# K of four tiles ahead of V, transfers in order of need, output weights in the first stage, eviction first in each slot, and an early gelu table

### Which function is being tuned?

```python
h = layernorm(x)
q, k, v = split(h @ Wqkv + bqkv, 3)
q = q / norm(q);  k = k / norm(k)
kv = sum over rows of (k * v)                 # one row of 1024
x = x + (q * kv) @ Wout + bout
h = layernorm(x) * g1 + b1l
h = gelu(h @ ternary(w1).T + b1)              # 1024 -> 4096
h = layernorm(h) * g2 + b2l
x = x + h @ ternary(w2).T + b2                # 4096 -> 1024
# ternary(w) = clip(round(w / mean|w|), -1, 1) * mean|w|
```

### What was edited?

Seven things change. K is computed for tiles 0 to 3 before V of any tile, into a buffer kb4 with room for four; this buffer shares space with memory not in use at that time. The x tiles 2 to 7 are issued behind certain pieces of the K and V weights, and the feed-forward weight pieces start when the last V weight has landed; so all 84 pieces go over steps 4 to 31, three to a step, where before they went over steps 0 to 31, three and then two to a step. The K and V biases come as one row, which TensorE multiplies with ones into PSUM and ScalarE copies out, where before one transfer wrote them to 128 partitions. Six of eight pieces of the output weights load at step 20 of the first stage, two after it. In a slot of the second stage ScalarE evicts the query chunk first and takes the standard deviation, the store and the normalization of the tile before behind it, and VectorE moves the z eviction ahead of the reciprocal of the deviation. The query norms go into the attention product, ahead of its last eighth. In the third stage ScalarE runs a gelu of one element at the end of each group but the last. The ternary w1 buffer moves in memory; the hunks that only move buffers are left out below, but for the new one.

```diff
+NQ1 = 20
+NK = 4
...
+    with nc.sbuf_tensor("kb4", [128, 4 * D], F32) as kb4:
+        pass
...
+    with nc.sbuf_tensor("brow", [1, 2 * D], F32) as brow:
+        pass
...
@@ -178,8 +188,8 @@
     vwl = [S(f"vwl{i}") for i in range(8)]
-    wql = S("wql"); wol = S("wol")
-    idl = S("idl"); coll = S("coll"); bkvl = S("bkvl"); boutl = S("boutl")
+    wql = S("wql"); wol = [S(f"wol{i}") for i in range(2)]
+    idl = S("idl"); coll = S("coll"); bkl = S("bkl"); bkm = S("bkm"); bkd = S("bkd"); boutl = S("boutl")
     b2l = S("b2l"); sell = S("sell")
@@ -197,14 +207,13 @@
 
-    NQ1 = 20
     wseq = [("m1", i) for i in range(32)] + [("m2", i) for i in range(18)]
...
     NW = len(wseq)
-    wstep = [j for j in range(NT) for _ in range(3 if j < NW - 2 * NT else 2)]
+    wstep = [j for j in range(NK, NT) for _ in range(3)]
     assert len(wstep) == NW
@@ -277,6 +286,14 @@
 
+
+    kv_order = ([(j, 0) for j in range(NK)] + [(j, 1) for j in range(NK)]
+                + [(j, v) for j in range(NK, NT) for v in range(2)])
+    kv_pos = {x: i for i, x in enumerate(kv_order)}
+
+    def kbuf(j):
+        return kb4[:, j * D:(j + 1) * D] if j < NK else kb[:, :]
+
     z1T3 = z1T[:, :].rearrange("p (c t) -> p c t", c=8)
@@ -336,12 +359,16 @@
                                              in_=wqkv_d[c * 128:(c + 1) * 128, 0:D]), 16)
+                if j == 20:
+                    for c in range(6):
+                        wol[0].inc(gp.dma_start(out=wout[:, c * D:(c + 1) * D],
+                                                in_=wout_d[c * 128:(c + 1) * 128, :]), 16)
             accumulate(NT - 1)
...
             gp.wait_ge(acd.h, NT + 1)
-            for c in range(8):
-                wol.inc(gp.dma_start(out=wout[:, c * D:(c + 1) * D],
-                                     in_=wout_d[c * 128:(c + 1) * 128, :]), 16)
+            for c in range(6, 8):
+                wol[1].inc(gp.dma_start(out=wout[:, c * D:(c + 1) * D],
+                                        in_=wout_d[c * 128:(c + 1) * 128, :]), 16)
 
@@ -398,7 +425,9 @@
             idl.inc(sc.dma_start(out=identb[:, :], in_=ident_d.ap()), 16)
+            bkl.inc(sc.dma_start(out=brow[:, :], in_=bkv_d), 16)
             coll.inc(sc.dma_start(out=cols[:, :], in_=cols_d), 16)
+
             def ln_std(n, tile_scale, tile_bias):
@@ -440,29 +469,36 @@
                 ks = kst[:, (j % 4) * 3:(j % 4 + 1) * 3]
-                sc.wait_ge(kve.h, 2 * j + 1)
-                sc.activation(out=jk[:, :], in_=kb[:, :], func=AF.Square,
+                sc.wait_ge(kve.h, kv_pos[j, 0] + 1)
+                sc.activation(out=jk[:, :], in_=kbuf(j), func=AF.Square,
                               accum_out=ks[:, 0:1])
...
             sc.wait_ge(cini.h, 1)
-            for n in range(3):
+            for n in range(2):
                 ln_std(n, 1.0, cst[:, 0:1])
-            sc.wait_ge(kwl[7].h, 16)
-            bkvl.inc(sc.dma_start(out=bkvb[:, :], in_=bkv_d.broadcast_to([128, 2 * D])), 16)
-            for i in range(4):
-                load_w(i)
-            for n in range(3):
                 h1_norm(n)
+            sc.wait_ge(bkm.h, 1)
+            for v in range(2):
+                bkd.inc(sc.activation(out=bkvb[:, v * D:(v + 1) * D], in_=kvps[v + 1][:, :],
+                                      func=AF.Identity, bias=cst[:, 2:3]))
+            ln_std(2, 1.0, cst[:, 0:1])
+            h1_norm(2)
             for j in range(NT):
-                consume(of_step[j][0])
+                mine = of_step[j]
+                if j == NK:
+                    sc.wait_ge(vwl[7].h, 16)
+                    for i in range(4):
+                        load_w(i)
+                if mine:
+                    consume(mine[0])
                 if j + 3 < NT:
...
                     h1_norm(j + 3)
-                for i in of_step[j][1:]:
+                for i in mine[1:]:
                     consume(i)
@@ -530,19 +566,24 @@
                 if t >= 1:
+                    ln_std(NT + t - 1, 1.0 + EPS, cst[:, 1:2])
+                    store_x2(t - 1)
+                for h in halves[t][:1]:
+                    round2(h)
+                if t >= 1:
                     z1_norm(t - 1)
-                for h in halves[t][:2]:
-                    round2(h)
                 if i == 0:
...
                                           in_=mis[:, 16:20], func=AF.Sqrt))
+                for h in halves[t][1:2]:
+                    round2(h)
                 if s + 1 < NG:
...
                     round2(h)
-                ln_std(NT + t, 1.0 + EPS, cst[:, 1:2])
-                store_x2(t)
+            ln_std(2 * NT - 1, 1.0 + EPS, cst[:, 1:2])
+            store_x2(NT - 1)
             z1_norm(NT - 1)
@@ -573,6 +614,10 @@
                 sd2.inc(sc.activation(out=sv[:, 16:20], in_=sv[:, 12:16], func=AF.Sqrt))
+                if g + 1 < NG:
+                    sc.drain()
+                    sc.activation(out=kst[:, 0:1], in_=cst[:, 2:3], func=AF.Gelu,
+                                  bias=cst[:, 2:3])
 
@@ -588,9 +633,11 @@
             def kv_mm(j, v):
-                idx = 2 * j + v
+                idx = kv_pos[j, v]
                 if v == 0:
                     te.wait_ge(hev.h, j + 1)
+                if 1 <= idx < 3:
+                    te.wait_ge(bkd.h, idx)
                 if idx >= 3:
@@ -608,8 +655,17 @@
             transposes(0)
+            te.wait_ge(bkl.h, 16)
+            for k in range(4):
+                mm = te.matmul(out=kvps[1 + k // 2][:, (k % 2) * 512:(k % 2 + 1) * 512],
+                               lhsT=onesf[0:1, :], rhs=brow[0:1, k * 512:(k + 1) * 512],
+                               start=True, stop=True)
+            bkm.inc(mm)
             transposes(1)
             for j in range(NT):
+                if j == NK:
+                    for u in range(NK):
+                        kv_mm(u, 1)
                 kv_mm(j, 0)
@@ -621,7 +677,8 @@
                                       start=True, stop=True))
-                kv_mm(j, 1)
+                if j >= NK:
+                    kv_mm(j, 1)
 
@@ -666,10 +723,18 @@
 
+            def query_norms(s):
+                te.wait_ge(nad.h, 8 * s + 8)
+                for k in range(4):
+                    mm = te.matmul(out=mis[:, 16 + k:17 + k],
+                                   lhsT=nacc[:, k * 128:(k + 1) * 128],
+                                   rhs=onesf[:, 0:1], start=True, stop=True)
+                qnm.inc(mm)
+
             def attn(s, i):
...
                 if t == 0:
-                    te.wait_ge(wol.h, 16 * 8)
+                    te.wait_ge(wol[0].h, 16 * 6)
                 if t >= 2:
@@ -677,6 +742,10 @@
                         te.wait_ge(qrd.h, 8 * s + c + 1)
+                    if t == 0 and c == 6:
+                        te.wait_ge(wol[1].h, 16 * 2)
+                    if i == 0 and c == 7:
+                        query_norms(s)
                     for hh in range(2):
@@ -699,13 +768,6 @@
                 attn(s, i)
-                if i == 0:
-                    te.wait_ge(nad.h, 8 * s + 8)
-                    for k in range(4):
-                        mm = te.matmul(out=mis[:, 16 + k:17 + k],
-                                       lhsT=nacc[:, k * 128:(k + 1) * 128],
-                                       rhs=onesf[:, 0:1], start=True, stop=True)
-                    qnm.inc(mm)
                 if s + 1 < NG:
@@ -819,18 +881,20 @@
             def evac_k(j):
-                dv.wait_ge(kvm.h, 2 * j + 1)
-                if j >= 1:
+                idx = kv_pos[j, 0]
+                dv.wait_ge(kvm.h, idx + 1)
+                if j > NK:
                     dv.wait_ge(knd.h, j)
                     dv.wait_ge(pd.h, j)
-                kve.inc(dv.tensor_tensor(out=kb[:, :], in0=kvps[(2 * j) % 3][:, :],
+                kve.inc(dv.tensor_tensor(out=kbuf(j), in0=kvps[idx % 3][:, :],
                                          in1=bkvb[:, 0:D], op=ALU.add))
...
             def evac_v(j):
-                dv.wait_ge(kvm.h, 2 * j + 2)
+                idx = kv_pos[j, 1]
+                dv.wait_ge(kvm.h, idx + 1)
                 if j >= 1:
                     dv.wait_ge(acd.h, j + 1)
-                kve.inc(dv.tensor_tensor(out=vb[:, :], in0=kvps[(2 * j + 1) % 3][:, :],
+                kve.inc(dv.tensor_tensor(out=vb[:, :], in0=kvps[idx % 3][:, :],
                                          in1=bkvb[:, D:2 * D], op=ALU.add))
@@ -838,7 +902,7 @@
                 dv.drain()
-                pd.inc(dv.scalar_tensor_tensor(out=vb[:, :], in0=kb[:, :],
+                pd.inc(dv.scalar_tensor_tensor(out=vb[:, :], in0=kbuf(j),
                                                scalar=ks[:, 2:3], in1=vb[:, :],
@@ -863,11 +927,11 @@
             evac_t(1)
-            dv.wait_ge(bkvl.h, 16)
+            dv.wait_ge(bkd.h, 2)
             for j in range(NT):
-                if j >= 1:
-                    evac_v(j - 1)
-                    product(j - 1)
```

(28 more changed lines are left out.)

### What does the profiler show before the change?

One profiled execution on the slowest core, in us unless ns is written; L12 is line 12 of the kernel. 1 busy time (PEld: TensorE's weight loads), 2 busy tenths in 40 slices (PEclk: granted clock), 3 DMA queues, 4 the chain that ended last, 5 costly groups with the idle time before them and its releaser, 6 DMA issues.

```text
span 1536.8 us, 22552 instructions; the slowest of 8 cores (1527.8 to 1536.8 us)
## 1 busy us (share of the span) xinstructions
PE 1438.0 (94%) x6840; PEld 663.7 (43%) x6940; DVE 975.5 (63%) x1536; ACT 737.1 (48%) x1133; POOL 750.6 (49%) x453
## 2 busy tenths in 40 slices
PE   2699899978998888999999999999999999999998
PEld 1244344434444443444444444444444444444443
DVE  2488699638788787872862862862862862861861
ACT  1578676466676672540640740740740740740730
POOL 2134233365565551690790780780780880880870
PEclk9799999989999998899999999999999999999999
DMA  9799986466676662102002002002002002002001
GB/s 201 220 284 277 284 266 218 121 148 205 205 216 209 198 212 88 54 1 82 28 1 83 28 1 83 28 1 82 28 1 82 28 1 88 23 1 96 15 4 52
DMA packets 53263, 163.05 MB, mean 106 GB/s; under 512 B 6164, under 2 KB 6168, under 8 KB 53016
## 3 DMA queue, kind: packets, MB, share of 16 engines
q10 hardware_dynamic: 29952, 85.57, 17.5%
q1 hardware_dynamic: 18584, 67.65, 13.2%
q0 software_dynamic: 4608, 8.39, 3.6%
HBM read 136.41 MB, written 33.55 MB: 111 GB/s over the span
## 4 chain that ended last, share of the span: by engine, by line
PE 76%; DVE 6%; DMA 5%; POOL 4%; DVEq 4%; issue 3%; ACT 2%; ACTq 1%; POOLq 0%
PE y2p L745 29%; PE y1p L729 26%; PE kvps L603 12%; DMA wkv<-wqkv 3%; PE patt L681 2%; DVEq L793 2%; POOL accq L390 2%; DVE z1T L912 2%; DVE xr L924 1%; PE q0ps L638 1%; DMA wst<-w2t 1%; DMA wout_sb<-wout 1%; DVEq L928 1%; DVE stA L791 1%; DVE stA L792 1%
## 5 line engine op out<-in xcount | busy, mean ns | idle before, releaser
L729 PE MATMUL y1p<-z1T,w1q 128*128 128x512 bf16 x2001 | 453.5, 381 | 12.2 <-ACT h4r L566 8.6
L390 POOL TENSOR_TENSOR accq<-accq,sqb 128x512 f32<-128x512 f32 x248 | 420.9, 1697 | 56.9 <-ACT sqb L554 24.4
L745 PE MATMUL y2p<-w2q,h4T 128*128 128x512 fp8e4 x2048 | 444.6, 379 | 0.0
L965 DVE TENSOR_SCALAR h4T<-h4r,cols_sb 128x512 bf16<-128x512 bf16 x256 | 299.7, 1171 | 53.3 <-ACT h4r L566 53.2
L729 PEld LDWEIGHTS y1p<-z1T,w1q 128*128 128x128 fp8e4 x2048 | 194.9, 98 | 271.0 <-issue 53.2
L745 PEld LDWEIGHTS y2p<-w2q,h4T 128*128 128x128 bf16 x2048 | 200.4, 98 | 239.8
L603 PE MATMUL kvps<-wkv,z1T 128*128 128x512 bf16 x999 | 231.9, 388 | 13.7 <-DMA wkv<-wqkv 12.2
L566 ACT ACTIVATE h4r<-y1p,cols_sb,mc 128x512 bf16<-128x512 f32 x256 | 196.1, 769 | 58.9 <-PE y1p L729 57.2
L554 ACT ACTIVATE sqb<-h4r 128x512 f32<-128x512 bf16 x256 | 160.2, 626 | 86.4 <-POOL accq L390 85.8
L985 DVE SCALAR_TENSOR_TENSOR x2r<-y2p,sB,x2r 128x1024 f32<-128x1024 f32 x32 | 41.1, 1283 | 233.7 <-PE y2p L745 233.1
L387 POOL COPY accq<-sqb 128x512 f32<-128x512 f32 x8 | 6.7, 832 | 351.8 <-ACT sqb L554 351.8
(11 more groups left out here) (96 smaller groups left out, 1208.9 us busy)
## 6 DMA issues: line engine op xcount, KB each, us to landing
xr<-x SPq DMA_DIRECT2D x64, 512.0 KB, 5.1
wst<-w1t ACTq DMA_DIRECT2D x52, 512.0 KB, 6.1
wst<-w2t ACTq DMA_DIRECT2D x32, 512.0 KB, 6.1
x2scr<-xr ACTq DMA_DIRECT2D x32, 512.0 KB, 2.9
wst<-w2t ACTq DMA_DIRECT2D x64, 256.0 KB, 3.5
x2r<-x2scr SPq DMA_DIRECT2D x32, 512.0 KB, 3.3
out<-x2r SPq DMA_DIRECT2D x32, 512.0 KB, 2.6
wst<-w1t ACTq DMA_DIRECT2D x24, 256.0 KB, 3.4
```

The costliest lines, as they stand in the source:

```text
L390: aqd.inc(gp.tensor_tensor(out=a, in0=a, in1=b, op=ALU.add))
L729: mm = te.matmul(out=y1p[m % 2][:, :], lhsT=w1q[:, c * H + m * 128:c * H + (m + 1) * 128], rhs=z1T[:, c * T + g * 512:c * T + (g + 1) * 51 ...
L745: mm = te.matmul(out=y2p[t % 2][:, hh * 512:(hh + 1) * 512], lhsT=h4T[:, m * 512 + i * 128:m * 512 + (i + 1) * 128], rhs=w2q[:, m * D + hh ...
L965: h4d.inc(dv.tensor_scalar(out=h4T[:, m * 512:(m + 1) * 512], in0=hr, scalar1=cols[:, C_G2 + m:C_G2 + m + 1], scalar2=None, op0=ALU.mult))
```

### How long did it take before?

| what | value |
|---|---|
| time before, median of 3 | 1540.83 us (1538.75 to 1541.57) |
| the profiled execution's own time | 1538.32 us |
| its span, slowest core | 1536.8 us |
| TensorE busy | 1438.0 us, 94% |
| VectorE, ScalarE, GpSimd busy | 975.5, 737.1, 750.6 us |
| TensorE busy between 0 and 60 us | 17.50 us |
| TensorE busy between 300 and 400 us, granted clock | 82.35 us, 0.89 |
| VectorE and ScalarE busy between 100 and 150 us | 41.72, 41.86 us |
| transfers between 100 and 150 us | 290 GB/s, engines 0.93 busy |
| transfers between 200 and 300 us | 196 GB/s, engines 0.62 busy |
| transfers between 520 and 600 us | 178 GB/s, engines 0.54 busy |

### What happened to the run time?

Run time went down by 2.3%.

The changed kernel takes 1504.62 us (1502.62 to 1507.89, four executions) where the kernel before takes 1540.18 us: a ratio of 0.9771, with a 95% interval of 0.975 to 0.9792, so 35.6 us or 2.3% less. In some executions the cores of one die or both show a lower granted clock and take longer; the times here leave those executions out. The span of the slowest core fell from 1536.8 to 1502.2 us, 34.6 us, and its mean granted clock rose from 0.972 to 0.986.

The account below looks back on a forecast made before the run. TensorE, 94% busy, was taken to set the time nearly everywhere. Gains of 13 (first stage), 18 (second), 4 (between them) and 3 us (gelu) sum to 38, less 4 for new waits: 1507 us, range 1495 to 1521.

Parts of the forecast that it names:

- The second stage: Second stage, slots near 7.4 us: waits end when the chunk goes first and norms move into the attention product; 18 us gained.
- the last query chunk: Second stage: TensorE's waits of 15.0 us for this chunk end when it is evicted first.
- the norm sum: Second stage: waits of 5.3 us for it end when the norms go into the attention product.
- the slow matmuls behind them: Second stage: the slow matmuls behind each wait go too, within the 18 us.
- The first stage: First stage, to the first query matmul: an earlier start, less stalls at query and output weights; net 13 us gained.
- The head start: Start of first stage: last V weight at about 45 us with some 80 matmuls done; 20 us gained.
- mostly hide: First stage: the one vb buffer, 1.2 + 1.3 + 2.3 us a tile against 3.5, mostly hides in three PSUM buffers.
- the same stall as before: First stage: the query weights' stall returns, 5.7 us at 169.71, some 9 us in all.
- Early output weights: Between the stages their 7.84 us wait ends, but GpSimd's norm sum binds next: 4 gained; first-stage stall of about 6.
- The gelu table: Third stage: of a 1.28 us table load TensorE feels 0.63; seven groups give 3 us.
- The 4 us taken off for new waits: Whole kernel: 4 us subtracted from the summed gain of 38 for new waits.

### Why was the prediction right?

1. **The total.** The prediction was 1507 us, between 1495 and 1521; measured were 1504.62. The main cause of the gain is the order of ScalarE's and VectorE's work in a slot of the second stage: with that order alone the kernel took 1520.12 us beside 1540.33, 20 of the 35.6 us. Before, ScalarE waited (2.07 us in one slot of the trace) for statistics whose result TensorE did not need next, ahead of evicting the query chunk that it did need. With the order alone, TensorE's waits for that chunk fell from 15.0 to 0.5 us.
2. **The second stage was said to give 18 us and gave 23.** The forecast named two waits, 15.0 us for the last query chunk and 5.3 for the norm sum, and counted on the slow matmuls behind them to go too. That is the right mechanism, but the clock's part was undersized. With the order alone, TensorE's idle time over seven groups fell by only 8.8 us, since new waits of 7.6 us came at the z transposes, and its busy time for the same matmuls fell by 11.6 us, as the granted clock rose from 0.94 to 1.00. Behind a wait of 3.74 us it had been 0.50, the lower of TensorE's two levels, for some 6 us. The norm sum (GpSimd's sum of squares, from which the query norms are made) came out otherwise than said: in the changed kernel the waits for it are 5.0 us, where they were 5.3.
3. **The early norms were not sized by themselves.** With the order and the early norms the kernel took 1510.92 us, 9 less than with the order alone, and on six of eight cores the seven groups took 216 to 218 us and not 225 to 230. In the changed kernel they take 227 to 232 us on every core. What the early norms gave within the groups is thus lost again when the rest of the change is added; why stays open.
4. **The first stage was said to give 13 us net and gave 2.4.** This is the term that failed. The head start was right: 20 us forecast, 19.8 measured at tile 6. The forecast charged 7 against it. Missing were about 5 us at tile 7, where the V products of four tiles in a row queue for the one buffer that holds V (vb) at 5.3 us each, which the forecast had said would mostly hide; and some 5 around the burst of the query weights, which it took as the same stall as before. TensorE's waits between 60 and 290 us rose from 4.8 to 6.8 us over the cores to 13.0 to 19.3, and the slowest core's granted clock there fell from 0.99 to 0.96. The output weights took 7, near the 6 forecast. With the first stage alone changed, and the output weights loaded behind it as before, the kernel took 1532.12 us, 8 less and not 19.
5. **Early output weights were taken as 4 gained between the stages against 6 lost in the first.** The gain was 4.3 between the stages, part of it from the early norms. With these weights issued after the stage again, and all else as changed, the kernel took 1497 to 1499 us in two executions: that part of the change costs some 7 us. The sign was forecast, the size was not.
6. **The gelu table was said to give 3 and gives 5.3**, 0.75 us in each of seven periods, where the trace before shows a wait of 0.63. By time alone (1536.55 us, a ratio of 0.9957, from 0.9912 to 1.0001) it isn't told from nothing; the periods in the trace tell it. Seven waits of 0.63 us make 4.4, so the forecast's 3 was below its own row.
7. **The 4 us taken off for new waits** were near in size, with 5.2 at the z transposes, but the 23 us of the second stage already hold them. That the sum came out within 3 us is luck, owed to errors that cancel: 11 too much in the first stage, against 5 too little in the second, 2 at the gelu, and the 4 taken off.

What the lead of the first stage was lost to is settled in part. It is not the idle time of the transfers: for 10 us (60 to 70) they moved nothing, and a kernel that filled this time with weight pieces, at 284 and 291 GB/s, took 1509.42 us and waited in the same places. The share of the output weights is shown by their removal. That of the chain through the V buffer is read from the trace (the wait at tile 7 is 3.1 us with idle and with busy transfers), and was not tried by giving it a second buffer. Why the burst of query weights costs more than before stays open; ScalarE took three pieces of feed-forward weights a step there before the change too.

### What carries over to other kernels?

On an engine that works strictly in order, put what another engine waits for ahead of any operation that itself has to wait, even a tiny one: moving a 0.29 us operation, with what stood around it, behind an eviction gave 20 us here over seven groups. Price a wait with the clock behind it: over half of these 20 us were matmuls at the lower level. Here a head start of 20 us was mostly lost to later stretches without slack of their own: look for the bursts that it will meet, and be slow to add another one there, since work moved out of a visible wait into a busy stage cost more here than it saved. Pieces of work taken early gained nothing where they lightened only the last steps. And when a gain can't be found on the slowest core, read the others: with the early norms six of eight cores gained 9 to 14 us in seven groups, where the slowest showed 0.6.

### What did the runs show that was not expected?

- Filling 10 us of fully idle transfers with useful ones changed nothing (1509.42 us against 1504.62): a stage with its transfers over 90% busy for most of its length did not gain from a better use of them. That it is bound by where they bunch instead is a reading of where the waits stand, and was not tried.
- A wait cost more than itself. With the slot order alone TensorE's idle time over seven groups fell by 8.8 us and the stretch by 20.4, as the granted clock went from 0.94 to 1.00. The eleven waits of 0.4 to 1.73 us that were left there cost no clock: it was 1.00 behind each. In the run with the early norms as well, waits of 1.27 and 1.58 us were followed by a granted clock of 0.61 and 0.59 over 4 us, so the length of a wait alone does not tell its price.
- The early norms shortened seven groups from 225 to 230 us to 216 to 218 on six of eight cores, and this gain was gone in the changed kernel (227 to 232 us).
- The gelu load of 1283 ns was worth 0.75 us a group, more than the 0.63 us of idle time that the trace put down to it.
